# Spectral mixing in 128-column matmuls: both parts of a complex weight per matmul, the two products joined after the transfer

## The chip, the cores and the metric

One Trainium2 chip, all 8 of its cores, each on 2 of the 16 images; the cores exchange nothing. The time is the device time of the slowest core, in microseconds (us). Engines in the rows: PE is TensorE's matmuls, PEld its weight loads, DVE is VectorE, ACT is ScalarE, POOL is GpSimd, SP is SyncE, which issues most DMAs (SPq).

## The reference, cut to what matters

```python
x = x + _L0_conv_ref(_gn(x), w1_re, w1_im, w2_re, w2_im)
x = x + _L1_conv_ref(_gn(x), ...)      # 1x1 and 7x7 convolutions, 8x8 patch FFTs, norm, gate, projection

def _L0_conv_ref(x, w1_re, w1_im, w2_re, w2_im):   # x: 16 x 32 x 128 x 128, here 2 images a core
    w1, w2 = w1_re + 1j * w1_im, w2_re + 1j * w2_im
    x_ft = jnp.fft.rfft2(x, axes=(-2, -1))
    top = jnp.einsum('bixy,ioxy->boxy', x_ft[:, :, :32, :32], w1)
    bot = jnp.einsum('bixy,ioxy->boxy', x_ft[:, :, -32:, :32], w2)
    ...                                            # placed into zeros, then irfft2
```

Only 64 x 32 modes of each image are kept, and at each of them a 32 x 32 complex matrix mixes the channels. Those matrices are 16 MB of float32 in all, and every core reads the whole of them.

## The kernel before

The program is one straight line of instructions for each engine, tied by semaphores. In order of time:

Stage 1 (about 0 to 45 us). The two images are transformed into spectra by matmuls; the mean and deviation of the group norm are folded in. The result is XS.

Mixing (about 45 to 95 us). The modes are cut into CHUNKS = 4 chunks. `load_weights` (L491) brings a chunk's weights Wm in four DMAs of 1 MB, by part (real or imaginary) and half (which four of the eight kx of a group of partitions), in pieces of 2 KB. `act_bd` and `dve_bd` copy XS into a block-diagonal matrix bd, twice: `by_re` to multiply the real parts, and `by_im`, the same data turned by i (real and imaginary rows exchanged, one negated), to multiply the imaginary ones. `pe_mix` (L920) takes, for each mode pair, a block of 32 columns of bd as the stationary operand (PEld) and streams 64 columns of Wm (two modes of 32 output channels), one matmul for each part, both added up in the same PSUM bank. Four groups g write four quarters of the partitions. A float32 matmul stands in the trace as two pairs of a weight load and a matmul, so that a chunk has 256 pairs, and a part and half of it has 64. Ahead of two of the last chunk's parts stand `pe_warm` matmuls of 128 columns, which compute nothing that is used.

`act_y` and `dve_y` copy a chunk's two banks to ys, and `store_spectra` (L500) sends them to DRAM in eight DMAs of 32 KB: six from SP's queue, two from POOL's. On SP the stores stand behind all the weights and two loads of `basis`; those of the last chunk wait only for its copies.

After mixing. TensorE makes the first taps of another table (`pe_taps`, with warm matmuls between). SP issues the loads of tables and small_w, waits until every store has landed, and then fetches one image's spectrum into Y (`sp_spectra`, L422), after it the image x1n, more of `basis`, and the 2 MB table toep. `pe_rows(0)` (L692) waits for Y and turns it back along the rows: four banks of 64 pairs. `pe_cols` follows, DVE adds x (L1333), ACT squares, the next group norm is computed, and the normalised image is split in two float16 tiles: ACT makes xh (L1078), DVE and POOL make xl (L1390, L578), after DVE has normalised the image in two halves (L1382, `dve_normal`). SP moves the splits into xs, for which all that follows waits (the second part of the network, some 225 us, for both images). `pe_rows(1)` for the other image's spectrum, fetched into the same Y once `pe_rows(0)` is done, runs beside this.

SP executes its DMA issues in the order in which they are written; a wait there holds everything behind it. The same holds for each engine.

Of the kernel before, what the change touches and what calls it, by code (L numbers as in the profile page):

```python
# [34 lines left out]
B = BATCH // NCORES  # L35
# [3 lines left out]
NKY = 2 * M1  # L39
BANK = 512  # L40
# [71 lines left out]
WARM = (8, 10, 5, 18, 13, 12, 4)  # L112
# [11 lines left out]
TABLES = [int(n) for n in np.cumsum([0, 4 * HL * HQ // 2, 2 * W, 2 * PP, P, PP, P])]  # L124
# [18 lines left out]
def dft_constants():  # L143
# [63 lines left out]
    pair = np.kron(np.ones((2, 1)), np.eye(PP))  # L207
    f32 = np.float32
# [3 lines left out]
                                  inv2.reshape(P, 2 * PP), avg4, pair, fold], 1).astype(f32),  # L212
# [5 lines left out]
def build(nc, x, x_by_row, mix_w, w1x1, taps_qk, toep_v, small_w,  # L218
          fh, gw, tables, basis, tapscale, ident, out):

    spectra = nc.dram_tensor("spectra", [2, M1 // 4, 2 * 4, B, KX * C], F32).ap()
    rows_dram = nc.dram_tensor("rows_dram", [P, 4 * BANK], F32).ap()
    ctx = ExitStack()
    with ctx:
# [10 lines left out]
        eh_sb, cw_sb, inv_sb, avg4_sb, pair_sb, fold_sb = (tables_sb[:, a:z] for a, z in zip(TABLES, TABLES[1:]))  # L235
# [9 lines left out]
        Wm = [sb(early, f"Wm{n}", [P, 2, KX, QH, C]) for n in range(CHUNKS - 1)]  # L245
# [4 lines left out]
        Wm.append(sb(early, f"Wm{CHUNKS - 1}", [P, 2, KX, QH, C]))  # L250
# [19 lines left out]
        ys = [sb(early, f"ys{n}", [P, 2, 2, K8, C]) for n in range(CHUNKS)]  # L270
# [13 lines left out]
        bd1 = sb(early, "bd1", [P, KX, 2, QH, 4, 2 * B])  # L284
# [4 lines left out]
        bd = [sb(early, "bd0", [P, KX, 2, QH, 4, 2 * B]), bd1]  # L289
# [57 lines left out]
        y_out = sem("y_out"); y_out_pool = sem("y_out_pool")  # L347
# [34 lines left out]
        BD_ACT, BD_DVE = (2, 3), (22, 9)  # L382
# [11 lines left out]
        def x_split(t):  # L394

            src = x1n[:, :].rearrange("p (r w) -> p r w", w=W)
            n, h = PS - PAD, PB // 2
            return ([(t[:, 0, :, PAD:PS], src[:, :, 0:n])] +
                    [(t[:, a:z, :, :].rearrange("p t r c -> p r t c"),
                      src[:, :, PS * a - PAD:PS * z - PAD].rearrange("p r (t c) -> p r t c", c=PS))  # L400
                     for a, z in ((1, h), (h, XL_SPLIT), (XL_SPLIT, PB))] +
                    [(t[:, PB, :, 0:PAD], src[:, :, W - PAD:W])])

# [87 lines left out]
        def load_weights(sp, n):  # L491

            for part in range(2):
                for half in range(2):
                    ks = slice(K8 // 2 * half, K8 // 2 * (half + 1))
                    into, weights = (w.rearrange("p r (g k) q o -> p r g k (q o)", g=GRP)[:, part, :, ks]
                                     for w in (Wm[n], mix_w[n]))
                    sp.dma_start(into, weights).then_inc(wm_in[n][part][half], 16)

        def store_spectra(eng, n, groups, stored):  # L500


            j, hf = CHUNK[n]
            eng.wait_ge(y_act, n + 1)
            eng.wait_ge(y_dve, n + 1)
# [96 lines left out]
        def _(pool):  # L602
# [5 lines left out]
            nc.gpsimd.memset(bd[0][:, :, :, :, :, :], 0.0).then_inc(bd_zero, 1)  # L608
# [4 lines left out]
            pool.wait_ge(s1_row_dft, 8 * B)  # L613
            pool.wait_ge(s1_sq, B - 1)
            nc.gpsimd.memset(bd[1][:, :, :, :, :, :], 0.0).then_inc(bd_zero, 1)
# [76 lines left out]
        def pe_rows(i):  # L692
# [3 lines left out]
            pe.wait_ge(y_in, 16 * (i + 1))  # L696
# [3 lines left out]
            for f in range(4):  # L700
                for o in range(8):
# [161 lines left out]
        def pe_body(b, last_image):  # L863
# [13 lines left out]
            for part in range(2):  # L877
                pe_v(b, part)
                pe_warm(WARM[6] * part, 0)
                pe_inv(b, 6 + part)  # L880
            pe_warm(WARM[6], 0)
# [14 lines left out]
            for u in range(3, UNITS):  # L896
                if u == len(V_BANK) and last_image:
                    pe_warm(WARM[5], 6)
# [21 lines left out]
        def pe_mix(n):  # L920
# [48 lines left out]
        def _(pe):  # L969
# [7 lines left out]
            pe_warm(WARM[0], 7)  # L977
# [4 lines left out]
            pe.wait_ge(y_act, CHUNKS)  # L982
            pe.wait_ge(y_dve, CHUNKS)
            pe_taps(range(EARLY_T // 2))
            pe_warm(WARM[3], 0)
# [13 lines left out]
            pe_warm(WARM[4], 7)  # L999
# [15 lines left out]
        def act_stage1(act, i):  # L1015
# [12 lines left out]
            for half in range(2):  # L1028
                if half == 1 and i == B - 1:
                    act.wait_ge(bd_zero, 1)  # L1030
                    act.wait_ge(s1_XS, 2 * i + 1)
                    for k in (2, 3):
                        src, by_re, _ = bd_parts(0, k)
                        nc.scalar.copy(by_re[:, :, :, :, i], src[:, :, :, :, i]).then_inc(bd_act, 1)
# [138 lines left out]
        def bd_parts(n, k):  # L1173
# [4 lines left out]
            by_re, by_im = (bd[n % 2][rows, :, v, :, k, :].rearrange("p x q (r b) -> p q x r b", r=2) for v in range(2))  # L1178
            return src, by_re, by_im
# [14 lines left out]
        def act_bd(act, n):  # L1194

            bd_ready(act, n)
            for k in range(3):
                src, by_re, _ = bd_parts(n, k)
                nc.scalar.copy(merged(by_re), merged(src)).then_inc(bd_act, 1)

        def y_rows(n, qp):

            return ys[n][:, qp], bank[(2 * n + qp) % 4][:, :].rearrange("p (k q c) -> p q k c", k=K8, q=2)

        def act_y(act, n):

            act.wait_ge(mixed, 2 * n + 1)
            o, i = y_rows(n, 0)
# [9 lines left out]
        def _(act):  # L1218
# [8 lines left out]
            for n in range(CHUNKS):  # L1227
                if n + 1 < CHUNKS:
                    act_bd(act, n + 1)
                act_y(act, n)  # L1230
# [32 lines left out]
        def dve_stage1(dve, i):  # L1263
# [34 lines left out]
            for k in (1, 2, 3, 0):  # L1298
                if k == 0:
                    dve.wait_ge(s1_dc, i + 1)  # L1300
                dve_bd_image(dve, i, k, i == 0 or k < 2)

        def dve_bd_image(dve, i, k, by_re_too):

            src, by_re, by_im = bd_parts(0, k)
            if by_re_too:
                nc.vector.tensor_copy(by_re[:, :, :, :, i], src[:, :, :, :, i]).then_inc(bd_dve, 1)
            nc.vector.tensor_copy(by_im[:, :, :, 1, i], src[:, :, :, 0, i]).then_inc(bd_dve, 1)
            nc.vector.tensor_scalar(by_im[:, :, :, 0, i], src[:, :, :, 1, i], -1.0, None, ALU.mult).then_inc(bd_dve, 1)

        def dve_bd(dve, n):

            bd_ready(dve, n)
            src, by_re, _ = bd_parts(n, 3)
# [310 lines left out]
```

## Time and profile before

| what | us |
|---|---|
| median of 3 runs | 386.93 (385.29 to 388.44) |
| span of the profiled execution, slowest core (core 6) | 384.9 |
| spans of the other cores | 377.0 to 381.3 |
| TensorE busy on that core | 303.8 (79%) |
| DMA packets of that core | 34364, 55.50 MB |

The profile is of one execution, its slowest core. The page has its span from the first to the last instruction; the three measured times lie 0.4 to 3.5 us above that span. Idle time in square brackets is that of the engine just before the row, with what ended it; "issue" there means that the profile shows nothing that the engine waited for.

### The profile page before, as it was taken

How to read it: one execution, taken by the hardware profiler on the slowest of the kernel's cores; microseconds unless marked ns; L12 is line 12 of the kernel's file. 1: busy time of each engine (PE TensorE's matmuls, PEld its weight loads, DVE VectorE, ACT ScalarE, POOL GpSimd, SP SyncE). 2: the span in 40 equal slices, each digit the busy share in tenths (PEclk: the TensorE clock that was granted, in tenths of full speed). 3: DMA queues.
4: the chain of work that ended last, by engine and by line, in shares of the span. 5: the costliest groups of instructions: out<-in, count | busy, mean ns of one | idle time of the engine just before them, and what ended most of it. 6: DMA issues, size and time to landing. Idle time of an engine off the chain costs nothing.

```text
span 384.9 us, 9982 instructions; the slowest of 8 cores (377.0 to 384.9 us)
## 1 busy us (share of the span) xinstructions
PE 303.8 (79%) x4420; PEld 222.3 (58%) x4420; DVE 172.2 (45%) x309; ACT 174.4 (45%) x306; POOL 49.3 (13%) x46
## 2 busy tenths in 40 slices
PE   0989536449844994799969999985789999998894
PEld 0957436338844694755547555653575558654563
DVE  0965603302200672512437165879550349265933
ACT  1474501200222693546664626853454677524531
POOL 4000401101100055000000000815004000001400
PEclk9989966758965998569995999999959999999998
DMA  7999999951599539905791340006974541400026
GB/s 163 315 284 323 321 311 301 273 151 32 123 230 238 221 72 177 215 15 119 177 209 33 83 139 0 2 0 133 187 197 118 123 116 35 97 14 0 2 58 161
DMA packets 34364, 55.50 MB, mean 144 GB/s; under 512 B 4104, under 2 KB 18440, under 8 KB 33288
## 3 DMA queue, kind: packets, MB, share of 16 engines
q1 hardware_dynamic: 33776, 54.46, 55.0%
q8 instruction: 35, 0.57, 0.6%
q0 software_dynamic: 256, 0.26, 0.3%
q10 hardware_dynamic: 288, 0.13, 0.1%
q14 instruction: 9, 0.07, 0.1%
HBM read 33.47 MB, written 6.29 MB: 103 GB/s over the span
## 4 chain that ended last, share of the span: by engine, by line
PE 60%; issue 10%; DMA 8%; ACT 7%; DVE 5%; SPq 5%; POOL 3%; DVEq 0%; ACTq 0%; POOLq 0%
PE bank L765 23%; PE bank L938 6%; PE bank L755 5%; PE bank L663 5%; PE bank L724 4%; SPq L434 4%; DMA xs<-xl 4%; PE bank L820 3%; PE bank L857 3%; POOL xl L578 3%; PE bank L676 2%; DMA xt<-in_x_by_row 2%; ACT xh L1078 2%; PE bank L703 2%; PE bank L918 2%
## 5 line engine op out<-in xcount | busy, mean ns | idle before, releaser
L765 PE MATMUL bank<-xk,T 128*64 128x256 f32 x768 | 99.7, 414 | 2.5 <-ACT xk L1094 1.7
L765 PEld LDWEIGHTS bank<-xk,T 128*64 128x64 f32 x768 | 57.2, 143 | 45.3 <-issue 14.5
L1131 ACT ACTIVATE qks<-bank 64x512 f32<-64x512 f32 x64 | 37.9, 592 | 36.4 <-PE bank L765 36.0
L755 PE MATMUL bank<-w,xs 96*128 96x48 f16 x1088 | 38.8, 198 | 15.4 <-DMA xs<-xl 11.2
L755 PEld LDWEIGHTS bank<-w,xs 96*128 96x128 f16 x1088 | 36.8, 106 | 19.1 <-DMA xs<-xl 11.9
L1408 DVE TENSOR_TENSOR qks<-qks 128x512 f32<-128x512 f32 x32 | 20.5, 687 | 56.6 <-DMA qks<-qks 56.6
L1400 DVE COPY xk<-bank 128x480 f32<-128x480 f32 (+1 forms) x52 | 31.1, 624 | 29.3 <-PE bank L755 26.8
L1094 ACT ACTIVATE xk<-bank 128x480 f32<-128x480 f32 x60 | 32.8, 572 | 22.0 <-PE bank L755 21.4
L938 PE MATMUL bank<-Wm,bd 128*32 128x64 f32 x1024 | 24.1, 274 | 23.5 <-issue 21.5
L938 PEld LDWEIGHTS bank<-Wm,bd 128*32 128x32 f32 x1024 | 22.3, 147 | 25.2 <-issue 22.8
L599 POOL TENSOR_TENSOR o_sb<-o_sb,tmp 128x1024 f32<-128x1024 f32 x5 | 14.6, 2950 | 148.3 <-DVE tmp L1485 148.3
L663 PE MATMUL bank<-fh_sb,xt 128*128 128x128 f32 x128 | 18.1, 313 | 9.5 <-DMA xt<-in_x_by_row 9.5
L663 PEld LDWEIGHTS bank<-fh_sb,xt 128*128 128x128 f32 x128 | 17.8, 229 | 9.4 <-issue 9.4
L1333 DVE SCALAR_TENSOR_TENSOR x1n<-bank,x1n 128x512 f32<-128x512 f32 x16 | 11.0, 690 | 27.2 <-PE bank L724 27.2
L857 PE MATMUL bank<-tmp,small_w_sb 64*128 64x256 f32 x128 | 18.8, 417 | 4.9 <-DVE x1c L1432 4.4
L918 PEld LDWEIGHTS bank<-ident_sb 128*128 128x128 f32 x164 | 20.2, 201 | 3.2 <-issue 3.1
L918 PE MATMUL bank<-ident_sb 128*128 128x128 f32 x164 | 22.0, 290 | 0.0
L703 PE MATMUL bank<-tables_sb,Y 128*32 128x64 f32 x512 | 13.3, 281 | 10.4 <-issue 5.9
L1325 DVE COPY ys<-bank 128x512 f32<-128x512 f32 x4 | 2.8, 692 | 39.4 <-PE bank L938 39.4
L1168 ACT ACTIVATE tmp<-bank 128x512 f32<-128x512 f32 x16 | 9.3, 597 | 22.3 <-PE bank L842 22.3
L1209 ACT COPY ys<-bank 128x512 f32<-128x512 f32 x4 | 2.3, 586 | 37.7 <-PE bank L938 37.7
L703 PEld LDWEIGHTS bank<-tables_sb,Y 128*32 128x32 f32 x512 | 12.8, 190 | 10.7 <-issue 10.6
(107 smaller groups left out, 380.5 us busy)
## 6 DMA issues: line engine op xcount, KB each, us to landing
Wm<-in_mix_w SPq DMA_DIRECT2D x16, 1024.0 KB, 19.1
xt<-in_x_by_row SPq DMA_DIRECT2D x8, 512.0 KB, 10.3
x1n<-in_x SPq DMA_DIRECT2D x8, 512.0 KB, 10.0
qks<-qks SPq DMA_DIRECT2D x64, 64.0 KB, 2.0
qks<-qks SPq DMA_DIRECT2D x32, 128.0 KB, 2.3
out_y<-x1c SPq DMA_DIRECT2D x32, 128.0 KB, 2.3
xs<-xh SPq DMA_DIRECT2D x12, 272.0 KB, 6.4
basis<-in_basis SPq DMA_DIRECT2D x4, 784.0 KB
```

The lines of the kernel that those rows point to most:

```text
L434: sp.dma_start(xs[s * C:(s + 1) * C, a:z, PAD + hl * HQ:PAD + (hl + 1) * HQ, :], src[hl * C:(hl + 1) * C, a:z, :, :]).then_inc(xs_in[hl], 16)
L663: last = nc.tensor.matmul(bank[f % 4][:, c * P:(c + 1) * P], xt[i][:, 4 * f + c, :], fh_sb[:, :], start=True, stop=True)
L703: last = nc.tensor.matmul(bank[ROW_BANK[f]][32 * s:32 * s + 32, o * 64:(o + 1) * 64], Y[:, :, 8 * f + o], eh_sb[:, s * 64:(s + 1) * 64], s ...
L755: last = nc.tensor.matmul(bank[PW_BANK[r % 4]][:, k * GC:(k + 1) * GC], xs[:, p, PS * rb:PS * rb + WR, :].rearrange("k r c -> k (r c)"), w ...
L765: last = nc.tensor.matmul(bank[to][64 * e:64 * e + 64, i * NP:(i + 1) * NP], T[:, g * GC + ch, t, :], xk[:, ch, :, t:t + PB].rearrange("p ...
L857: last = nc.tensor.matmul(bank[PJ_BANK[jc % 2][s]][:, 0:NP], projw_sb[half, e * P:(e + 1) * P], tmp[jc % 2][half, :].rearrange("p (j e n) ...
L918: nc.tensor.matmul(bank[to][:, 0:P], ident_sb[:, :], ident_sb[:, :], start=True, stop=True)
L938: last = nc.tensor.matmul(bank[m % 4][32 * g:32 * g + 2 * MIX, k * 2 * C:(k + 1) * 2 * C], bd[n % 2][:, K8 * g + k, part, 2 * qp:2 * qp + ...
L1094: nc.scalar.activation(o, i, ACT.Copy).then_inc(pw_act, 1)
L1131: last = nc.scalar.activation(dst[e][u % RING][64 * e:64 * e + 64], bank[4 + ty][64 * e:64 * e + 64, :], ACT.Copy)
L1400: nc.vector.tensor_copy(o, i).then_inc(pw_dve, 1)
L1408: last = nc.vector.tensor_tensor(KS[e][u % RING], QQ[e][u % RING], KS[e][u % RING], ALU.mult)
```

## The change

A matmul of the mixing now streams 128 columns: the real and the imaginary part of the weight side by side, against one copy of the inputs. The two products land in different columns of a bank, and are not added there. ys and the spectra in DRAM have both (NPART = 2). When an image's spectrum is fetched back, the product with the imaginary part comes in two more DMAs into Y_im, with real and imaginary rows exchanged, and DVE joins them: Y = sign * Y_im + Y, in two pieces of 8 and 24 channels (`dve_join`). `pe_rows` waits for the pieces instead of for the DMA.

With it: the weights lie in DRAM so that a part and half is 8 KB in one piece per partition, and come by half, then part; a half's matmuls start when both of its parts are there; each of a chunk's halves and mode pairs has a bank of its own, so that ACT and DVE each copy two banks for a chunk (before, one); `by_im` and its copies are gone, ACT fills two quarters of bd and DVE two; both bd tiles are zeroed at the start; the warm matmuls inside the mixing (10 and 5) are gone; the join of image 0 stands on DVE ahead of the additions of x, that of image 1 between the two halves of `dve_normal`.

```diff
 def pe_mix(n):
             if n >= 2:
-                pe.wait_ge(y_act, n - 1)
-                pe.wait_ge(y_dve, n - 1)
-            for part in range(2):
-                for half in range(2):
-                    if n == CHUNKS - 1 and part == half:
-                        pe_warm(WARM[1 + part], 7)
+                pe.wait_ge(y_act, 2 * (n - 1))
+                pe.wait_ge(y_dve, 2 * (n - 1))
+            for half in range(2):
+                for part in range(NPART):
                     pe.wait_ge(wm_in[n][part][half], 16)
-                    for qp in range(2):
-                        m = 2 * n + qp
-                        for k in range(K8 // 2 * half, K8 // 2 * (half + 1)):
-                            for g in range(GRP):
-                                last = nc.tensor.matmul(
-                                    bank[m % 4][32 * g:32 * g + 2 * MIX, k * 2 * C:(k + 1) * 2 * C],
-                                    bd[n % 2][:, K8 * g + k, part, 2 * qp:2 * qp + 2].rearrange("p q k m -> p (q k m)"),
-                                    Wm[n][:, part, K8 * g + k, 2 * qp:2 * qp + 2].rearrange("p q o -> p (q o)"),
-                                    start=(part == 0 and k == 0), stop=(part == 1 and k == K8 - 1))
-                        if part == 1 and half == 1:
-                            last.then_inc(mixed, 1)
+                for qp in range(2):
+                    for k in range(K8 // 2):
+                        for g in range(GRP):
+                            last = nc.tensor.matmul(
+                                mix_bank(n, half, qp)[32 * g:32 * g + 2 * MIX, k * 4 * C:(k + 1) * 4 * C],
+                                bd[n % 2][:, K8 * g + K8 // 2 * half + k, 2 * qp:2 * qp + 2].rearrange(
+                                    "p q k m -> p (q k m)"),
+                                Wm[n][:, :, half, g, k, 2 * qp:2 * qp + 2].rearrange("p r q o -> p r (q o)"),
+                                start=True, stop=True)
+                last.then_inc(mixed, 1)
...
 def load_weights(sp, n):
-            for part in range(2):
-                for half in range(2):
-                    ks = slice(K8 // 2 * half, K8 // 2 * (half + 1))
-                    into, weights = (w.rearrange("p r (g k) q o -> p r g k (q o)", g=GRP)[:, part, :, ks]
-                                     for w in (Wm[n], mix_w[n]))
-                    sp.dma_start(into, weights).then_inc(wm_in[n][part][half], 16)
+            for half in range(2):
+                for part in range(NPART):
+                    sp.dma_start(Wm[n][:, part, half], mix_w[n, :, part, half]).then_inc(wm_in[n][part][half], 16)
...
 def store_spectra(eng, n, groups, stored):
-                    eng.dma_start(spectra[j, hf * QH + q:(hf + 1) * QH:2, :, :, g * K8 * C:(g + 1) * K8 * C].rearrange(
-                        "q m b e -> (m b) q e"), ys[n][at:at + MIX, :, q].rearrange("p u k c -> p u (k c)")
-                        ).then_inc(stored, 16)
+                    eng.dma_start(spectra[n, :, q:QH:2, :, :, g * K8 * C:(g + 1) * K8 * C
+                                          ].rearrange("r q m b e -> (m b) (r q) e"),
+                                  ys[n][at:at + MIX, :, :, q].rearrange("p r u k c -> p (r u) (k c)")).then_inc(stored, 16)
...
 def sp_spectra(sp, i):
             if i > 0:
                 sp.wait_ge(s1_filled, 4 * i)
-            sp.dma_start(Y[:, :, :], spectra[:, :, :, i].rearrange("j q m e -> (j q m) e")).then_inc(y_in, 16)
+                sp.wait_ge(y_joined, 2 * i)
+            sp.dma_start(Y[:, :, :], spectra[:, 0, :, :, i].rearrange("n q m e -> n (q m) e")).then_inc(y_in, 16)
+            for r in range(2):
+                sp.dma_start(Y_im[r:P:2, :, :], spectra[:, 1, :, 1 - r::2, i].rearrange("n q k e -> n (q k) e")
+                             ).then_inc(y_in, 16)
...
 def pe_rows(i):
-            pe.wait_ge(y_in, 16 * (i + 1))
+            pe.wait_ge(y_joined, 2 * i + 1)
...
             for f in range(4):
+                if f == 1:
+                    pe.wait_ge(y_joined, 2 * i + 2)
...
+        def dve_join(dve, i):
+            settle(dve)
+            dve.wait_ge(y_in, 48 * (i + 1))
+            for a, z in ((0, 8), (8, C)):
+                nc.vector.scalar_tensor_tensor(Y[:, :, a:z], Y_im[:, :, a:z], sign_sb[:, :], Y[:, :, a:z],
+                                               ALU.mult, ALU.add).then_inc(y_joined, 1)
...
             dve_taps(dve, T_DVE)
+            dve_join(dve, 0)
             for f in range(8):
                 dve_cols(dve, 0, 0, f)
             dve_stats(dve, 0, 0)
             dve_gn(dve, 0, 0)
             dve_std(dve, 0, 0)
             dve_normal(dve, 0, 0, 1)
+            dve_join(dve, 1)
             dve_normal(dve, 0, 0, 0)
```

## Rows read from the trace of the kernel before

**Rows 1.** Page, busy time (share, instructions); packets of queue q8, MB, share.

```profile
PE 303.8 (79%) x4420; PEld 222.3 (58%) x4420; DVE 172.2 (45%) x309; ACT 174.4 (45%) x306; POOL 49.3 (13%) x46
q8 instruction: 35, 0.57, 0.6%
```

**Rows 2.** Timeline of PE, 44 to 124: start, us, instruction, count [idle before, releaser].

```profile
45.01 1.87 PE L938 MATMUL bank<-Wm,bd 128*32 128x64 f32 x117 [1.96 <-ACT bd L1199]
52.52 3.64 PE L938 MATMUL bank<-Wm,bd 128*32 128x64 f32 x128 [5.64 <-issue]
57.62 3.64 PE L938 MATMUL bank<-Wm,bd 128*32 128x64 f32 x128 [1.46 <-issue]
...
79.80 3.64 PE L938 MATMUL bank<-Wm,bd 128*32 128x64 f32 x128 [5.28 <-issue]
85.99 0.64 PE L938 MATMUL bank<-Wm,bd 128*32 128x64 f32 x12 [2.56 <-issue]
86.56 3.63 PE L918 MATMUL bank<-ident_sb 128*128 128x128 f32 x20
90.13 2.89 PE L938 MATMUL bank<-Wm,bd 128*32 128x64 f32 x192
92.94 1.38 PE L918 MATMUL bank<-ident_sb 128*128 128x128 f32 x10
```

**Rows 3.** Tile Wm, window 59.3 to 59.6, its last two loads: issues; landing.

```profile
L498 SPq DMA_DIRECT2D Wm<-in_mix_w x2: 1068/2546/4025, 58.4 to 59.5; - x2
DMA to landing us min/median/max: 15.7/17.4/19.1
```

**Rows 4.** DMA queues, window 44 to 96: packets, MB, share.

```profile
q8 instruction: 9, 0.15, 1.1%
```

**Rows 5.** Windows: length, busy (instructions) of each engine, PE clock, DMA share, GB/s.

```profile
24.00:56.00 32.00, 22.05 (x373) 18.74 (x374) 15.59 (x41) 12.18 (x19) 4.02 (x2) 0.87 1.01 311
78.00:82.00 4.00, 2.20 (x84) 2.21 (x88) 0.00 (x0) 0.00 (x0) 0.00 (x0) 0.59 0.80 233
84.00:96.00 12.00, 9.36 (x298) 8.70 (x298) 2.52 (x8) 0.59 (x1) 1.00 (x2) 0.79 0.13 30
108.00:120.00 12.00, 5.41 (x199) 5.30 (x203) 0.00 (x0) 2.12 (x4) 0.00 (x0) 0.64 0.99 216
124.00:128.00 4.00, 4.00 (x13) 3.05 (x12) 1.80 (x5) 1.26 (x3) 0.00 (x0) 0.69 0.93 356
```

**Rows 6.** The chain that ended last, 84 to 140: start, us, what.

```profile
95.42 0.70 DVE ys L1325
...
98.41 3.19 DMA spectra<-ys
101.61 6.92 DMA Y<-spectra
...
108.66 4.78 PE bank L703 x174
113.44 5.93 issue
```

**Rows 7.** Timeline, all engines, from 134.

```profile
136.27 1.39 DVE L1382 TENSOR_SCALAR x1n<-x1n,gst 128x2144 f32<-128x2144 f32 x1
...
138.73 1.30 DVE L1382 TENSOR_SCALAR x1n<-x1n,gst 128x1952 f32<-128x1952 f32 x1 [1.07 <-ACT xh L1078]
...
140.07 5.44 DVE L1390 TENSOR_TENSOR xl<-x1n,xh 128x160 f16<-128x160 f32 x3
...
141.17 4.62 POOL L578 TENSOR_TENSOR xl<-x1n,xh 128x1024 f16<-128x1024 f32 x2 [2.52 <-ACT xh L1078]
```

**Rows 8.** Line 1333: DVE's three-operand instruction, ns min/median/max.

```profile
L1333 DVE SCALAR_TENSOR_TENSOR x1n<-bank,x1n x16: 679/691/692, 125.1 to 250.1; 128x512 f32<-128x512 f32 x16
```

**Rows 9.** Landing of the two fetches of Y, then of toep.

```profile
DMA to landing us min/median/max: 6.9/8.9/10.9
...
DMA to landing us min/median/max: 25.9/25.9/25.9
```

More of the change, by code:

```diff
@@ L39 @@
 NKY = 2 * M1
+NPART = 2
 BANK = 512
@@ L111 @@
 OUT_PARTS = 4
-WARM = (8, 10, 5, 18, 13, 12, 4)
+WARM = {"mix": 8, "spectra": 18, "xs": 13, "gate": 12, "inverse": 4}
 TAPS = TAP * TAP
@@ L121 @@
 T_ACT = [f for f in range(T_FILLS) if f not in T_DVE]
-TABLES = [int(n) for n in np.cumsum([0, 4 * HL * HQ // 2, 2 * W, 2 * PP, P, PP, P])]
+TABLES = [int(n) for n in np.cumsum([0, 4 * HL * HQ // 2, 2 * W, 2 * PP, P, PP, P, 1])]
 SMALL_W = [int(n) for n in np.cumsum([0, C16, C16, 2 * P, 1])]
@@ L244, in build @@
         early = ExitStack()
-        Wm = [sb(early, f"Wm{n}", [P, 2, KX, QH, C]) for n in range(CHUNKS - 1)]
+        after_weights = ExitStack()
+        sb(after_weights, "under_Y_im", [P, 2 * P * C + P * C])
+        Y_im = sb(after_weights, "Y_im", [P, KX, C])
+        after_weights.close()
+        Wm = [sb(early, f"Wm{n}", [P, 2, 2, GRP, K8 // 2, QH, C]) for n in range(CHUNKS - 1)]
         squares = ExitStack()
@@ L268, in build @@
         first.close()
-        ys = [sb(early, f"ys{n}", [P, 2, 2, K8, C]) for n in range(CHUNKS)]
+        ys = [sb(early, f"ys{n}", [P, NPART, 2, 2, K8, C]) for n in range(2)]
         def sb_basis(stack, n):
@@ L283, in build @@
         after_mix.close()
-        bd1 = sb(early, "bd1", [P, KX, 2, QH, 4, 2 * B])
+        ys += [sb(early, f"ys{n}", [P, NPART, 2, 2, K8, C]) for n in range(2, CHUNKS)]
         XS = sb(early, "XS", [P, M1 // 4, 2, KX, 2, B])
@@ L288, in build @@
         before_last.close()
-        bd = [sb(early, "bd0", [P, KX, 2, QH, 4, 2 * B]), bd1]
+        bd = [sb(early, f"bd{n}", [P, KX, QH, 4, 2 * B]) for n in range(2)]
         stage1 = ExitStack()
@@ L402, in x_split, with mix_bank @@
                     [(t[:, PB, :, 0:PAD], src[:, :, W - PAD:W])])
+        def mix_bank(n, half, qp):
+            return bank[4 * (n % 2) + 2 * half + qp]
         def settle(eng):
@@ L606, in _ @@
             pool.wait_ge(ones_set, 3)
-            nc.gpsimd.memset(bd[0][:, :, :, :, :, :], 0.0).then_inc(bd_zero, 1)
+            for n in range(2):
+                nc.gpsimd.memset(bd[n][:, :, :, :, :], 0.0).then_inc(bd_zero, 1)
             for i in range(B):
@@ L878, in pe_body @@
                 pe_v(b, part)
-                pe_warm(WARM[6] * part, 0)
+                pe_warm(WARM["inverse"] * part, 0)
                 pe_inv(b, 6 + part)
-            pe_warm(WARM[6], 0)
+            pe_warm(WARM["inverse"], 0)
             pe.wait_ge(summed, b * 7 + 7)
@@ L1177, in bd_parts @@
             src = XS[rows, hf * QH:(hf + 1) * QH, j]
-            by_re, by_im = (bd[n % 2][rows, :, v, :, k, :].rearrange("p x q (r b) -> p q x r b", r=2) for v in range(2))
-            return src, by_re, by_im
+            return src, bd[n % 2][rows, :, :, k, :].rearrange("p x q (r b) -> p q x r b", r=2)
         def merged(a):
@@ L1196, in act_bd, with y_rows, act_y @@
             bd_ready(act, n)
[L1197 to L1208, printed above, removed]
+            for k in range(2):
+                src, dst = bd_parts(n, k)
+                nc.scalar.copy(merged(dst), merged(src)).then_inc(bd_act, 1)
+        def y_rows(n, half, qp):
+            return (ys[n][:, :, qp, :, K8 // 2 * half:K8 // 2 * (half + 1)],
+                    mix_bank(n, half, qp)[:, :].rearrange("p (k r q c) -> p r q k c", k=K8 // 2, r=NPART, q=2))
+        def act_y(act, n, half):
+            act.wait_ge(mixed, 2 * n + half + 1)
+            o, i = y_rows(n, half, 0)
             nc.scalar.copy(o, i).then_inc(y_act, 1)
@@ L1229, in _ @@
                     act_bd(act, n + 1)
-                act_y(act, n)
+                for half in range(2):
+                    act_y(act, n, half)
             act_taps(act, [f for f in T_ACT if f < EARLY_T])
@@ L1297, in dve_stage1, with dve_y @@
             dve.wait_ge(bd_zero, 1)
[L1298 removed]
+            for k in (1, 2, 3, 0) if i == 0 else (1, 0):
                 if k == 0:
                     dve.wait_ge(s1_dc, i + 1)
[L1301 to L1309, printed above, removed]
+                src, dst = bd_parts(0, k)
+                nc.vector.tensor_copy(dst[:, :, :, :, i], src[:, :, :, :, i]).then_inc(bd_dve, 1)
         def dve_bd(dve, n):
             bd_ready(dve, n)
[L1314 to L1325 removed]
+            for k in range(2, 4):
+                src, dst = bd_parts(n, k)
+                nc.vector.tensor_copy(merged(dst), merged(src)).then_inc(bd_dve, 1)
+        def dve_y(dve, n, half):
+            dve.wait_ge(mixed, 2 * n + half + 1)
+            o, i = y_rows(n, half, 1)
+            nc.vector.tensor_copy(o, i).then_inc(y_dve, 1)
+        def dve_join(dve, i):
[4 more added lines that the diff above has]
+                                               ALU.mult, ALU.add).then_inc(y_joined, 1)
         def dve_cols(dve, b, d, f):
@@ L1549, in _ @@
                     dve_taps16(dve)
-                dve_y(dve, n)
+                for half in range(2):
+                    dve_y(dve, n, half)
             dve_taps(dve, T_DVE)
+            dve_join(dve, 0)
             for f in range(8):
```

48 lines of the change are left out of this document (19 added, 29 removed).

## The prediction

> **What bounds the kernel now.** I read first the timeline of TensorE through the mixing, then the landings of the weights, then what else moved in the idle times.
>
> The mixing is 1024 pairs, and they come in a pattern that the program doesn't have: 117 pairs, then five times about 128, then 12, with 1.5 to 5.6 us of idle between, all put down to "issue" [rows 2]. The program waits every 64 pairs, at the parts of the weights; a wait for weights would end at a multiple of 64, and 117 is none. Nor are the weights late. The last of them are issued at 59.5 and land at most 19.1 later, at 78.6 [rows 3], while TensorE mixes on until 95.4 [rows 2, 6], stands idle once more for 2.56 us at 83.4, and runs warm pairs for 5.0 [rows 2].
>
> What comes every 128 pairs is the program itself. Queue q8 moves 35 packets of 16.3 KB, and TensorE has 4420 weight loads and 4420 matmuls [rows 1]: one packet for 253 of its instructions, or, with the waits that stand alone among them, for about 256, which are 128 pairs. Nine such packets fall into the mixing [rows 4]. So TensorE stands still until its next block of instructions has come, behind a DMA share of 1.0 of weights [rows 5]. From one such resumption to the next it takes 5.1 us (52.5 to 57.6), then 22.2 for three (to 79.8, 7.4 each), then 6.2 (to 86.0) [rows 2], while 128 pairs themselves take 3.6 at most.
>
> Up to 95.4, then, the mixing is bound by the count of TensorE's instructions, not by their columns and not by the weights. Behind it the chain is plain: the last copy of ys, six stores, their landing, Y fetched (6.9), the rows with a stall of the same kind in their midst (5.9) [rows 6], and on through the normalisation.
>
> **Part by part.** *Instructions.* 512 pairs instead of 1024, and 30 warm pairs less. A pair of 64 columns takes 28.4 ns at the lower clock (3.64 for 128) and 15.1 at the full one (2.89 for 192) [rows 2]. Doubled columns make that 56.9 and 30.1, if the columns are what is paid for; both clocks give nearly the ratio of two, which speaks for it. So TensorE's work in the mixing stays the same, and there are half as many blocks to wait for.
>
> *New course of the mixing.* Nothing ahead of it changes on TensorE, so the first break is again after 117 pairs, and ends again at 52.5. That bound makes the earlier start (bd is filled sooner) worth nothing. A block of 128 wide pairs takes 3.9 us at full clock, 7.3 at half, about what it takes to fetch one (5.1 to 7.4): 52.5 to 59.8 to 67.1, the third then meets the last chunk's weights. Even at 8.6 for each block the third begins at 69.7 and the fourth, with the last 11 pairs, is there at 78.3. So the last landing, 78.6, decides. 64 wide pairs follow it: 1.9 to 3.6 us; I take 3.6, since TensorE has idled before. The mixing ends at 82.2 instead of 95.4. Of the 13.2 us gained 5.0 are the warm pairs (3.63 and 1.38), which ran after the weights were there; the rest is stalls and pairs that now lie ahead of the landing.
>
> *Copies.* 16 copies of a bank instead of 8, at 0.70 on DVE [rows 6]. The last half's two run side by side on two engines: 0.7 after the last pair, as now. The others stand beside TensorE. DVE's and ACT's copies into bd get fewer, and nobody waits for them now either.
>
> *Stores.* As many DMAs, each of 64 KB instead of 32. Now it takes 5.5 us from the end of the last copy (96.1) to the last landing (101.6) [rows 6], at a DMA share of 0.13 before [rows 5]. Then it starts at 82.9, when basis still moves, with three chunks' stores behind it: 1.2 MB, some 4 us at 300 GB/s. So 5.5 to 8 us; I take 6.7, and 89.6.
>
> *Y and its join.* The fetch takes 6.9 now [rows 6], with tables and small_w ahead of it. Half a megabyte more costs 1.7 us at 311 GB/s and 2.4 at 216 [rows 5]; I take 1.7, so Y and Y_im are there at 98.2. The first join has 256 elements a partition. The same instruction takes 0.69 for 512 [rows 8], so 0.35, and some 0.1 to start TensorE. The second piece (768 elements, 1.04) hides behind the first bank, which takes 1.75 (64 pairs of 4.78/175). The rows start at 98.7 against 108.66: 10.0 us gained.
>
> *Rows.* They take 13.2 us with the stall of 5.9, which I leave in [rows 6]. 1024 pairs' instructions less, 60 of the warm pairs and about 8 new waits make 1076, four blocks and 52: the block boundary moves 26 pairs to the rear in the rows and doesn't leave them. If the fetch of that block came sooner after its request, up to 5.9 would be gained; under x1n's and basis' traffic it takes as long as now. So 0, range -5.9 to +1.
>
> *Second join.* It stands in DVE's queue between the halves of dve_normal, and ACT, POOL and SP's moves of xs hang on what follows. It takes 1.4 (1024 elements). DVE idles there for 1.07 now (137.66 to 138.73), so dve_normal's second half moves by 0.35. DVE's xl then ends at 145.86 instead of 145.51, against POOL's 145.79 [rows 7]: 0.1 on the path; without that cover it would be 1.4. It also waits for Y_im of image 1. Today the second fetch of Y lands 10.9 after its issue, right behind toep, which takes 25.9 [rows 9]. By my sum it lands near 125.5, and the join is reached near 127.8: 2.3 us of cover. TensorE's second pe_rows, which waits for it, has cover until xs has landed, more than 10 us later.
>
> The sum: 10.0 - 0.1 - 0.3 for what the later stages' block boundaries may cost by their shift = 9.6 us.
>
> The Trainium skill names the blocks: "Runtime: NRT & Kernel Launch", section "Instruction fetch mechanics", has refills in blocks of 256 instructions (16 KiB), which the trace's packets bear out; but it also says that crossing a block is mostly hidden, since instructions are issued more slowly than they are filled. By that rule the idle times would come from elsewhere, and halving the instructions would give none of them back: the second rival's time, 385.3. The breaks at 117 and every 128 pairs speak against it.
>
> **The rivals.**
>
> *The weights land later (slower).* The place is the DMA stretch up to the last landing, now 311 GB/s in pieces of 2 KB [rows 5]. The pieces become 8 KB. Other loads in pieces of 8 KB (basis) and 16 KB (x1n) go at 233 and 216 GB/s [rows 5]. If the weights went at 233, their 16.8 MB would take 72 us instead of 54, all would be 18 later, and the kernel 8.4 slower: 395. It decides from 9.6 us on, which is 264 GB/s. Against it: toep, in pieces of 16 KB to all 128 partitions as the weights, goes at 356 [rows 5]; basis fills 98 partitions and x1n 32 for each DMA. The weights resemble toep in partitions, and basis in that each row of DRAM is read by a quarter. Chance 0.13.
>
> *The idle times aren't the blocks'.* Then the stalls stay, and what is gained is 5.0 of warm pairs, less 1.2 (stores), 1.7 (Y_im), 0.5 (join): 385.3. Only a cause unseen in the trace, which strikes every 128 pairs, could do this. 0.05.
>
> *A block takes longer to come behind packets of 8 KB.* At 12 us for a block, the fourth would come at 88.5, the mixing end at 88.8, and 6.6 of the gain be lost: 383.9. Behind x1n's pieces of 16 KB one took 9.5: the boundary before the stall in the rows lies 128 pairs earlier, 46 pairs after 108.66, so at 109.9, and the stall ends at 119.4 [rows 6]. That is somewhat more than behind 2 KB, not a multiple. 0.08.
>
> *The second join waits for its transfer.* If toep and the bytes ahead of it took 15% longer, Y_im would land some 2 us past its cover and hold dve_normal by 2 to 5: 379.3 to 382.3. 0.08.
>
> **How the numbers follow.** The profiled execution has a span of 384.9; the three times lie 0.4 to 3.5 above it, the median 2.0. The change touches nothing before the first or after the last instruction, so I take the 9.6 off the median too: 386.9 - 9.6 = 377.3. The forecast has 0.66. Its own bounds: stores and Y at their worst take 2 off, the last half at full clock gives 1.7, and weights at 356 GB/s instead of 311 would land 6.8 sooner, of which block fetches let perhaps 3 through. That makes 372.5 to 380. Up to the rivals at 383.9 and 385.3 the range is 372.5 to 385.5; the slower rival (0.13) and a tail of 0.05 stay outside. One per cent, 3.9 us, is about what a measurement of this kernel can tell from no change; faster than 383.1 come the forecast, the late join and a little of the rest, 0.77; slower than 390.8 only the first rival with most of its chance, 0.11; between, 0.12.
>
> **What would show it.** The mixing in 512 pairs with breaks after 117 and then every 128, the last pairs right after the last landing near 78.6, and its end near 82. Last store landed near 90, rows from about 99, still with a stall of some 6, dve_normal ten earlier than 136.3. Wrong would be: weights landing after 85, breaks of more than 9 us, or DVE idle at the second join. A span shorter by less than 6 with the mixing over at 82 would mean that the transfers behind it gave the gain back.

## The result, and the profile after

The changed kernel takes 395.33 us (394.62 to 396.16, 4 runs) against 386.44 of the kernel before (4 runs): ratio 1.0228, 95% interval 1.0166 to 1.0289. It is slower by 2.3%, where 2.5% faster was forecast. A ratio, here and below, is taken over executions in the chip's fast state alone, while a median is over all of them, so the two can differ by a few tenths of a per cent. The span of its slowest core, core 1, is 393.1; the other cores have 387.2 to 392.6.

The mixing first, which the prediction worked out. The timeline of TensorE, as in [rows 2]:

```profile
42.31 8.33 PE L948 MATMUL bank<-Wm,bd 128*32 128x128 f32 x243
52.95 5.95 PE L948 MATMUL bank<-Wm,bd 128*32 128x128 f32 x126 [2.31 <-issue]
61.54 0.73 PE L948 MATMUL bank<-Wm,bd 128*32 128x128 f32 x15 [2.64 <-issue]
66.18 3.64 PE L948 MATMUL bank<-Wm,bd 128*32 128x128 f32 x64 [3.91 <-DMA Wm<-in_mix_w]
74.85 3.64 PE L948 MATMUL bank<-Wm,bd 128*32 128x128 f32 x64 [5.02 <-DMA Wm<-in_mix_w]
```

512 pairs. The break after 117 isn't there on this core (its block came in time), those after 245 and 373 are (243 and 243 + 126; a few records are missing), and from 66 on TensorE waits for weights, by name, where before it waited for "issue". The last 64 pairs take 3.64 at the lower clock. The mixing ends at 78.5; before, at 95.4.

Then the chain that ended last, as in [rows 6]; start, us, what:

```profile
78.55 0.70 DVE ys L1326
...
82.40 4.37 DMA spectra<-ys
...
88.06 24.16 DMA Y_im<-spectra
...
112.94 5.51 PE bank L716 x201
118.45 6.27 issue
...
127.68 17.51 DMA Y_im<-spectra
...
145.30 1.41 DVE Y L1333 x2
146.71 3.15 DVE x1n L1391
149.88 3.50 DVE xl L1399 x3
```

The stores have landed at 86.8 instead of 101.6: 14.8 us gained, more than the 12.0 forecast. The next row takes it all back. From the first issue (86.8) Y and Y_im need 25.4 us, where Y needed 6.92 [rows 6], and the rows start at 112.9 instead of 108.7. The second fetch, issued at 126.5, lands at 145.2, and now DVE waits for it in its join, between the halves of dve_normal. So the kernel is 4.3 us behind the one before when the rows start, 5.5 when dve_normal starts (141.79 against 136.27) and 7.6 when xl is done (153.38 against 145.79); the span is 8.2 longer.

What the DMA engines did meanwhile, by windows of the changed kernel; the last two columns are the DMA share and GB/s:

```profile
92.00:104.00 12.00, 0.00 (x0) 0.00 (x0) 0.00 (x0) 0.00 (x0) 0.00 (x0) 0.56 1.03 161
104.00:112.00 8.00, 0.00 (x0) 0.00 (x0) 0.00 (x0) 0.00 (x0) 0.00 (x0) 0.50 1.05 225
...
134.00:144.00 10.00, 8.59 (x145) 7.28 (x144) 5.45 (x17) 7.94 (x18) 1.81 (x7) 0.81 0.25 95
```

and the queues from 134 to 144, packets, MB, share of 16 engines; below it all packets from 126 to 132.5, with their sizes:

```profile
q1 hardware_dynamic: 237, 0.93, 24.1%
...
DMA packets 58, 0.68 MB, mean 105 GB/s; under 512 B 5, under 2 KB 5, under 8 KB 5
```

From 134 to 144 nothing but the second fetch is under way, someone waits for it, and yet the engines are busy for a quarter: 95 GB/s, with 237 packets of 4 KB. A quarter of 16 engines is 4, and 4 is the leading dimension of the changed fetch: `spectra[:, 0, :, :, i]` as `n (q m) e`, with n the four chunks, which are no longer at one pitch with q, since the part lies between. Before, `j q m` were one dimension of 128. The Trainium skill states just this rule: "DMA: Bandwidth & Descriptors", section "Why a DMA increments its semaphore by 16 and not by 1", has a DMA run on the largest count up to 16 that divides the slowest dimension on both sides. With 4 on the DRAM side that is 4 engines, and the trace agrees (0.25).

The second line shows what the slow fetch does to the others. The second spectrum's fetch is issued at 126.5, but nearly all packets up to 132.5 are above 8 KB, so they are toep's and not its own, and these too come at a quarter of the engines' time (25.5%). toep needs 42.0 us from its issue at 92.0 where it needed 25.9 [rows 9]. That fits a remainder of toep on the few engines that the first fetch had kept busy, with the second fetch queued behind it there.

### The profile page after: what moved, and what is told of

The parts are those of the page before. It is cut to its first block, busy times and chain, and to the rows that moved or that the text cites. A ratio compares the mean times of both kernels' runs of the same rounds, so it can differ in the third digit from the quotient of the medians.

```text
span 393.1 us, 8884 instructions; the slowest of 8 cores (387.2 to 393.1 us)
## 1 busy us (share of the span) xinstructions
PE 304.8 (78%) x3878; PEld 221.8 (56%) x3878; DVE 169.9 (43%) x280; ACT 175.0 (45%) x307; POOL 44.8 (11%) x46
## 4 chain that ended last, share of the span: by engine, by line
PE 50%; DMA 24%; SPq 7%; DVE 7%; issue 5%; ACT 5%; POOL 1%; DVEq 0%; ACTq 0%; POOLq 0%
PE bank L778 22%; DMA Y_im<-spectra 11%; DMA Wm<-in_mix_w 7%; PE bank L768 5%; SPq L451 5%; PE bank L674 5%; PE bank L833 3%; DMA xs<-xl 3%; PE bank L870 3%; PE bank L687 2%; PE bank L716 2%; PE bank L737 2%; PE bank L842 2%; DMA xt<-in_x_by_row 1%; POOL xl L591 1%
## 5 line engine op out<-in xcount | busy, mean ns | idle before, releaser
L768 PEld LDWEIGHTS bank<-w,xs 96*128 96x128 f16 x1088 | 36.0, 105 | 18.4 <-DMA xs<-xl 9.9
L948 PE MATMUL bank<-Wm,bd 128*32 128x128 f32 x512 | 22.3, 349 | 13.9 <-DMA Wm<-in_mix_w 8.9
L716 PEld LDWEIGHTS bank<-tables_sb,Y 128*32 128x32 f32 x512 | 13.2, 182 | 31.7 <-issue 29.1
L948 PEld LDWEIGHTS bank<-Wm,bd 128*32 128x32 f32 x512 | 20.3, 142 | 15.6 <-issue 15.4
L870 PE MATMUL bank<-tmp,small_w_sb 64*128 64x256 f32 x128 | 19.8, 434 | 4.9 <-DVE x1c L1441 4.4
L737 PE MATMUL bank<-tables_sb,qks 128*128 128x256 f32 x64 | 18.8, 449 | 1.1 <-ACT qks L1062 1.1
L931 PEld LDWEIGHTS bank<-ident_sb 128*128 128x128 f32 x134 | 17.8, 214 | 3.0 <-issue 2.9
L931 PE MATMUL bank<-ident_sb 128*128 128x128 f32 x134 | 19.2, 304 | 0.0
L1062 ACT ACTIVATE qks<-bank 128x256 f32<-128x256 f32 x8 | 4.2, 623 | 32.9 <-PE bank L716 32.9
```

The costliest lines, as they stand in the source:

```text
L716: last = nc.tensor.matmul(bank[ROW_BANK[f]][32 * s:32 * s + 32, o * 64:(o + 1) * 64], Y[:, :, 8 * f + o], eh_sb[:, s * 64:(s + 1) * 64], s ...
L737: last = nc.tensor.matmul(bank[COL_BANK[f % 2]][:, r * 256:(r + 1) * 256], rows_sb[q // 8][:, q % 8].rearrange("p l o -> p (l o)"), cw_sb[ ...
L768: last = nc.tensor.matmul(bank[PW_BANK[r % 4]][:, k * GC:(k + 1) * GC], xs[:, p, PS * rb:PS * rb + WR, :].rearrange("k r c -> k (r c)"), w ...
L870: last = nc.tensor.matmul(bank[PJ_BANK[jc % 2][s]][:, 0:NP], projw_sb[half, e * P:(e + 1) * P], tmp[jc % 2][half, :].rearrange("p (j e n) ...
L931: nc.tensor.matmul(bank[to][:, 0:P], ident_sb[:, :], ident_sb[:, :], start=True, stop=True)
L948: last = nc.tensor.matmul(mix_bank(n, half, qp)[32 * g:32 * g + 2 * MIX, k * 4 * C:(k + 1) * 4 * C], bd[n % 2][:, K8 * g + K8 // 2 * half ...
```

## The experiments

Each stands by its ratio to runs of the kernel before on the same chip.

**The kernel before, with a leading dimension of 4 in its fetch.** The same bytes, pieces and instructions; only the address pattern of spectra in DRAM has a gap.

```diff
-    spectra = nc.dram_tensor("spectra", [2, M1 // 4, 2 * 4, B, KX * C], F32).ap()
+    spectra = nc.dram_tensor("spectra", [CHUNKS, 2, QH, 2 * 4, B, KX * C], F32).ap()
-            sp.dma_start(Y[:, :, :], spectra[:, :, :, i].rearrange("j q m e -> (j q m) e")).then_inc(y_in, 16)
+            sp.dma_start(Y[:, :, :], spectra[:, 0, :, :, i].rearrange("n q m e -> n (q m) e")).then_inc(y_in, 16)
```

> The kernel before, with only the layout of the spectra in DRAM changed (chunk outermost, with a gap), so that its fetch of Y has a leading dimension of 4; the bytes are as before. Theory A: the 512 KB take at least 5 us on 4 engines, and those four then hold up x1n, basis and toep: slower by 4 to 10 us, 390 to 396. Theory B: within 1 us of the kernel before.

398.3 us, ratio 1.0332 (1.0257 to 1.0406): 12 us slower, beyond what was expected of it, and enough by itself for a result on the wrong side. Its chain, around the fetch and the stall in the rows:

```profile
101.42 18.30 DMA Y<-spectra
...
124.63 7.95 issue
```

18.3 us for the half megabyte that took 6.92 [rows 6].

**The changed kernel, fetched by rows of one pitch.** The two parts lie side by side for each group of eight kx, so that n, q and m are one dimension again; pieces are 1 KB.

```diff
-    spectra = nc.dram_tensor("spectra", [CHUNKS, NPART, QH, 2 * 4, B, KX * C], F32).ap()
+    spectra = nc.dram_tensor("spectra", [CHUNKS, QH, 2 * 4, B, GRP, NPART, K8 * C], F32).ap()
-            sp.dma_start(Y[:, :, :], spectra[:, 0, :, :, i].rearrange("n q m e -> n (q m) e")).then_inc(y_in, 16)
+            sp.dma_start(Y[:, :, :].rearrange("p (g k) c -> p g (k c)", g=GRP),
+                         spectra[:, :, :, i, :, 0].rearrange("n q m g e -> (n q m) g e")).then_inc(y_in, 16)
...
-                sp.dma_start(Y_im[r:P:2, :, :], spectra[:, 1, :, 1 - r::2, i].rearrange("n q k e -> n (q k) e")
+                sp.dma_start(Y_im[r:P:2, :, :].rearrange("p (g k) c -> p g (k c)", g=GRP),
+                             spectra[:, :, 1 - r::2, i, :, 1].rearrange("n q k g e -> (n q k) g e")
...
-        ys = [sb(early, f"ys{n}", [P, NPART, 2, 2, K8, C]) for n in range(2)]
+        ys = [sb(early, f"ys{n}", [P, 2, 2, NPART, K8, C]) for n in range(2)]
...
```

> The changed kernel with the spectra in DRAM laid out so that the two parts lie side by side for each group of eight kx, and the fetches of an image's spectrum have 128 (Y) and 64 (Y_im) rows as their leading dimension instead of the four chunks, in pieces of 1 KB instead of 4. The kernel before with a leading dimension of 4 and the same bytes as always has meanwhile taken 12 us more, its Y 18 us from issue to rows instead of 7. Theory A (the fetch runs on 4 of the 16 DMA engines and holds up the loads behind it): Y and Y_im land 8 to 11 us after issue instead of 25, rows start at 95 to 99, the second join waits for nothing, 376 to 380 us. Theory B (the bytes make it late): landing beyond 105 still, 388 or more.

380.22 us, ratio 0.9807 (0.9745 to 0.9868), at the upper end of what theory A expected. The bytes are those of the changed kernel, so theory B falls. Its timeline of TensorE on its slowest core:

```profile
76.40 3.64 PE L948 MATMUL bank<-Wm,bd 128*32 128x128 f32 x64 [6.84 <-DMA Wm<-in_mix_w]
...
102.02 5.30 PE L716 MATMUL bank<-tables_sb,Y 128*32 128x64 f32 x201 [10.10 <-DVE Y L1333]
...
131.51 6.10 PE L716 MATMUL bank<-tables_sb,Y 128*32 128x64 f32 x256 [0.28 <-DVE Y L1333]
```

The rows start at 102.0 on this core and at 93.6 to 97.2 on the other seven; the second join waits for nothing. The slowest core is outside theory A's 95 to 99: its last fetch lands 12.6 us after its issue, those of the others 6.3 to 7.3 after theirs.

**The changed kernel's own layout, fetched by chunk.** The experiment above changed the pieces and the stores too. Here the layout and the 4 KB pieces are the changed kernel's, and each fetch is four DMAs:

```diff
-            sp.dma_start(Y[:, :, :], spectra[:, 0, :, :, i].rearrange("n q m e -> n (q m) e")).then_inc(y_in, 16)
+            for n in range(CHUNKS):
+                sp.dma_start(Y[32 * n:32 * n + 32, :, :], spectra[n, 0, :, :, i].rearrange("q m e -> (q m) e")
+                             ).then_inc(y_in, 16)
...
```

> The changed kernel with its own layout in DRAM and its 4 KB pieces, but each of the three fetches of an image's spectrum cut into four DMAs, one for each chunk, whose leading dimension is 32 or 16 rows instead of 4 chunks. It parts the number of engines from e5_fetch_16's other changes (1 KB pieces, stores of 2 KB pieces). If the count of engines is the cause: the last of the 12 lands 11 to 14 us after the first issue (9 more issues at 0.5 us are in it), rows start at 98 to 102, the second join waits for nothing, 379 to 385 us, 10 or more below the changed kernel. If the layout or the size of the pieces is the cause: no better than the changed kernel's 395.

381.53 us, ratio 0.9852 (0.9779 to 0.9925). Neither layout nor pieces, then, but what the leading dimension is. Its chain between the stores and the rows ends with

```profile
96.84 2.50 DMA Y_im<-spectra
```

the last of the 12, 2.5 us after its issue and 10.0 after the first (89.4). One thing was not as expected: the second join still waits for its transfer, by 1.3 to 3.3 us on the eight cores. On the slowest core:

```profile
132.12 1.42 DVE L1335 SCALAR_TENSOR_TENSOR Y<-Y_im,tables_sb,Y 128x256 f32<-128x256 f32 x2 [2.50 <-DMA Y_im<-spectra]
```

Its twelve issues take from 112.8 to 119.6, behind toep, which lands at 127.5. So this version repairs the first fetch, and the second in part. In time the two versions are not apart by more than their intervals.

**Nothing beside the fetch, on few engines and on many.** SP waits for the first spectrum before it issues x1n and what follows:

```diff
             sp_spectra(sp, 0)
+            sp.wait_ge(y_in, 48)
             sp_x(sp, 0, 0)
```

In the changed kernel as it is:

> The changed kernel as it is, with its fetches on few engines, and the same wait: x1n, basis and toep only when the first spectrum has landed. It parts the fetch's own slowness from what it does to the loads behind it. Theory A with four engines moving 1 MB at 25 GB/s each: 10.5 us at least, about 12 from issue to landing instead of 25, so rows start near 99; the loads behind come 10 us later than before, x1n near 112, toep near 128. Time 383 to 389, faster than the changed kernel by 6 to 12. If the four engines alone aren't the cause, the landing stays at 20 us or more.

393.19 us, ratio 1.0186 (1.0128 to 1.0245), where 383 to 389 was expected. The step that it was made for came in part: the landing is 10 us earlier, but 15.4 after the first issue and not 12, and the rows start at 101.8 to 105.6 and not near 99. The time did not follow. In its chain the first fetch takes 14.2 us from its last issue instead of 24.2, so 10 of the 25 us were other loads on the same engines:

```profile
90.67 14.17 DMA Y_im<-spectra
...
118.72 26.81 DMA Y_im<-spectra
...
145.62 1.41 DVE Y L1334 x2
```

The second fetch now comes when toep, held back, is still on its way, runs on into the moves of xs, and ends where it ended before, at 145.5; DVE stands idle for it at the second join for 12.3 us on this core and 5.8 to 11.7 on the others. Its window from 92 to 103, with the first fetch alone, shows the same quarter (share, GB/s at the end):

```profile
92.00:103.00 11.00, 1.49 (x51) 1.36 (x47) 1.38 (x2) 1.20 (x2) 0.00 (x0) 0.79 0.25 90
```

In the kernel with the fetch by rows of one pitch:

> e5_fetch_16 with one wait more on SP: the image x1n, and basis and toep behind it, are issued only when the first image's spectrum (Y and Y_im) has landed. In e5_fetch_16 the last of the three fetches lands 7 to 13 us after its issue, with x1n's 16 KB pieces on the same engines. If they hold it up: it lands within 5 to 6 us, the rows start 2 to 5 us earlier; x1n then lands near 108, before the column stage needs it, and the time falls by 2 to 4 us to 376 or so. Rival: what is held back is late in its turn (toep and the second fetch land 5 us later, the second join waits) and the time stays or rises.

377.93 us, ratio 0.9802 (0.9756 to 0.9848), the same as without the wait (0.9807), where 2 to 4 us less was expected. The last of the three lands 4.7 us after its issue instead of 12.6 on the slowest core:

```profile
90.17 4.73 DMA Y_im<-spectra
```

On the other cores it had taken 6 to 7, so there was less to gain than the slowest core showed. The rival came true in a small way: on three of the eight cores the second join waits, by 0.2 to 1.0 us.

**Twice the instructions, the same data.** As the fetch by rows of one pitch, but each 128-column matmul is two of 64:

```diff
+                            for part in range(NPART):
                                 last = nc.tensor.matmul(
-                                mix_bank(n, half, qp)[32 * g:32 * g + 2 * MIX, k * 4 * C:(k + 1) * 4 * C],
...
-                                Wm[n][:, :, half, g, k, 2 * qp:2 * qp + 2].rearrange("p r q o -> p r (q o)"),
+                                    Wm[n][:, part, half, g, k, 2 * qp:2 * qp + 2].rearrange("p q o -> p (q o)"),
```

> As e5_fetch_16, but the mixing in 1024 pairs of 64 columns instead of 512 of 128; the data, the DMAs, the banks, the copies and the joins are the same. If the mixing is bound by how fast TensorE's blocks of instructions come (the prediction): breaks every 128 pairs again, mixing over at 86 to 90 instead of 78, time 8 to 11 us above e5_fetch_16. If it is bound by the weights' landing or the columns: within 1 us of e5_fetch_16.

387.61 us, ratio 1.0015 (0.9983 to 1.0048), against 0.9807 with 512 pairs: 2.1% or 8.0 us by the ratios, 7.4 by the medians, for the same columns, from the same weights, between the same DMAs. Its timeline of TensorE has the old pattern back:

```profile
43.53 2.29 PE L949 MATMUL bank<-Wm,bd 128*32 128x64 f32 x117
50.23 3.47 PE L949 MATMUL bank<-Wm,bd 128*32 128x64 f32 x127 [4.41 <-issue]
58.44 3.77 PE L949 MATMUL bank<-Wm,bd 128*32 128x64 f32 x127 [4.74 <-issue]
65.66 3.66 PE L949 MATMUL bank<-Wm,bd 128*32 128x64 f32 x128 [3.46 <-issue]
...
89.30 0.52 PE L949 MATMUL bank<-Wm,bd 128*32 128x64 f32 x17 [1.76 <-issue]
```

and eight packets of q8 in the mixing (43 to 90),

```profile
q8 instruction: 8, 0.13, 1.2%
```

where five come with 512 pairs. In the kernel before, too, one packet of q8 goes with one stall: six windows of its mixing, each ending where TensorE resumes, hold exactly one each, and so does the stall in the rows. The last of the six, 83.5 to 86:

```profile
q8 instruction: 1, 0.02, 2.7%
```

The count of instructions sets the time, then, and the packets come with the stalls: these are the blocks of instructions.

**The kernel before without the 15 warm matmuls in the mixing.** `WARM = (8, 0, 0, 18, 13, 12, 4)`.

> The kernel before without the 10 and 5 warm matmuls inside the mixing. The prediction's term: they lie on the path with 5.0 us, so up to 5.0 faster, 382. Rival: they pay for themselves by the clock, since the 256 pairs behind them then take 7.3 us at the lower clock instead of 4.0 at the full one: 1.7 faster or none, 385 to 387.

Ratio 1.0007 (0.9959 to 1.0054): none of the 5.0 us. The rival's time was right, but its reason is not what the profile shows. The last pairs of the mixing on the slowest core, at a granted clock of 0.81 and a DMA share of 0.17 (86 to 94):

```profile
85.66 2.41 PE L938 MATMUL bank<-Wm,bd 128*32 128x64 f32 x127 [1.46 <-issue]
89.60 2.31 PE L938 MATMUL bank<-Wm,bd 128*32 128x64 f32 x128 [1.53 <-issue]
93.60 0.46 PE L938 MATMUL bank<-Wm,bd 128*32 128x64 f32 x13 [1.70 <-issue]
```

The 256 pairs take 4.7 us and not 7.3, which is 18 ns a pair, where the lower clock has 28.4 and the full one 15.1. What has come in place of the warm pairs is waiting: 4.7 us in three stalls, where rows 2 of the kernel before have none behind its first warm pairs. Blocks come every 3.9 to 4.0 us here (85.66, 89.60, 93.60), and nearly as often in the version above with 1024 pairs, which has no warm pairs in its mixing either (81.18, 85.20, 89.30). In the kernel before, 298 pairs, warm ones included, run from 85.99 to 95.35, which is 4.0 us for 128. By this estimate the warm pairs cost nothing because TensorE would otherwise wait for its instructions. This run's profile is of one of its longer executions (391.48 us), so the sizes are a hint and not a measurement.

**The kernel before with weights in pieces of 8 KB.**

```diff
-    mix_w = mix_w.reshape(2, 2, C, C, 4, 2, QH, KX).transpose(0, 5, 4, 2, 1, 7, 6, 3).reshape(CHUNKS, P, 2, KX, QH, C)
+    mix_w = mix_w.reshape(2, 2, C, C, 4, 2, QH, GRP, 2, K8 // 2).transpose(0, 5, 4, 2, 1, 8, 7, 9, 6, 3).reshape(
+        CHUNKS, P, 2, 2, GRP, K8 // 2, QH, C)
...
+                    sp.dma_start(Wm[n][:, part, half], mix_w[n, :, part, half]).then_inc(wm_in[n][part][half], 16)
```

> The kernel before with the weights in DRAM and in Wm laid out as in the changed kernel, so that each of the 16 loads has pieces of 8 KB instead of 2; nothing else. In the changed kernel the last weights landed at 73.4 to 75.3 against 77.4 to 80.4. If the piece does that: landings 4 to 5 us earlier here too. If the mixing is bound by instruction blocks, the time stays within 2 us of the kernel before; if by the weights, it falls by 4 to 5.

384.19 us, ratio 0.9929 (0.9891 to 0.9967): 2.7 us, between the two cases. The last weights land at 70.8 to 73.6 on the eight cores, earlier as expected. The window 24 to 56 of it, to be read against 311 GB/s in [rows 5]:

```profile
24.00:56.00 32.00, 23.99 (x373) 19.80 (x374) 14.81 (x41) 12.23 (x18) 4.02 (x2) 0.75 0.98 334
```

The larger pieces move faster, not slower. Why a mixing that waits for instruction blocks gains from it is not shown; the blocks may come sooner when the loads are over sooner, but nothing here tries that.

**The best version.** The one with the fetch and the wait of above, and warm matmuls where TensorE waits for the last half's weights:

```diff
             for half in range(2):
+                if n == CHUNKS - 1 and half == 1:
+                    pe.wait_ge(y_act, 5)
+                    pe_warm(16, 0)
                 for part in range(NPART):
```

> e8_fetch_16_alone with 16 warm matmuls ahead of the last half's weights, while TensorE waits for them. In e5_fetch_16 the last 64 pairs take 3.64 us, at the lower clock, after 6.8 us of idle time. If the warm pairs keep the clock: 1.9 to 2.3, 1.3 to 1.7 us less than e8_fetch_16_alone. Rival: the warm pairs bring the next block of instructions forward, or run on past the landing: no gain.

374.82 us, ratio 0.9713 (0.9675 to 0.9751), against 0.9802 (0.9756 to 0.9848) without them. The last half takes 2.3 us instead of 3.6, as its chain shows:

```profile
71.95 5.04 PE bank L932 x32
76.99 2.29 PE bank L952 x64
```

That is 1.3 of the 3.1 us between the medians; the tap matmuls right behind run faster as well (64 in 2.26 us instead of 3.57), but they were not on the chain, and where the rest comes from stays open.

## Why the prediction was wrong, step by step

**The failed step** is in "Y and its join": "Half a megabyte more costs 1.7 us at 311 GB/s and 2.4 at 216". I priced bytes at a rate of all 16 engines, both ends of the range included, and put Y and Y_im at 98.2, 8.6 us after the issue. The diff changes the address pattern of the fetch too, from one dimension of 128 to 4 by 32, and that puts it on 4 engines, 90 to 95 GB/s: 25.4 us measured. Of the 17 too many, about 10 are x1n's and the others' packets on those same engines (the wait of the experiment took them away) and the rest is the slow fetch itself. The kernel before with this one pattern loses 12 us. The changed kernel with the pattern repaired, in two different ways, is 1.5 and 1.9% faster than the kernel before instead of 2.3% slower. The rows of the kernel before don't show it, since its fetch leads with 128; the diff did, and the rule of the Trainium skill cited above turns it into a number.

**"By my sum it lands near 125.5"**, for the second fetch, failed for the same cause: 145.2. The rival "the second join waits for its transfer" came true on top, with DVE idle for 2.1 us. Its reason holds in part: toep took 42.0 us instead of 25.9 and stood ahead of the fetch until about 132.5, but not through more bytes ahead of it on all engines, as the rival had it. From 134 on the fetch was alone, and its own four engines took until 145.2.

**The slower rival** gave 395, the measured time, by another mechanism. It had the weights late by 18; the last landed on this core at 74.7, 3.9 earlier than before. Its number is no credit to it.

**The mixing** held. Blocks of instructions bind it, shown by 512 against 1024 pairs; halving them lets the landing decide; 3.6 us for the last half. The mixing was to end at 82.2 and ended at 78.5, because the weights landed sooner, which was in the range but priced at nothing in the sum.

**The warm pairs** were a wrong part of a sum that held. "Of the 13.2 us gained 5.0 are the warm pairs": taken out alone they give nothing (in the profile, stalls of the same length stand in their place), and put where TensorE waits for weights they give time.

**Stores** were to take 6.7 from the last copy to the landing and took 7.5 (79.25 to 86.77), inside the bounds. **Rows** kept their stall, 6.27. **The forecast without the failed step** can be read from the repaired kernel: 377.3 was forecast, 380.2 measured (379.4 by the ratio), still 2 to 3 short; on its slowest core Y_im lands 13.8 us after the first issue beside x1n, against the 8.6 of the sum. **The chances** had a slip: the five that are named (0.66, 0.13, 0.05, 0.08, 0.08) add up to 1.00 and leave nothing for the tail of 0.05.

## What to carry to other kernels

When a change gives a tensor in DRAM a new dimension, write down the leading dimension of each DMA that reads it, on both sides: if it falls from 128 to 4, the transfer runs on a quarter of the engines, and it also holds up what is queued on them (10 of 25 us here, and toep's 42.0 instead of 25.9). A trace shows it as a DMA share stuck near a simple fraction (0.25 here) while someone waits. And where TensorE stands still for "issue" at a steady count of instructions that the program doesn't have, fewer instructions are worth more than fewer columns: some 8 us for 512 pairs here. Before taking out work that computes nothing, ask whether its place would only be filled by such a wait.

## What the runs showed of the hardware that I had not expected

- From 24 to 56 us, with loads in pieces of 8 KB to all 128 partitions, a core moved 323 to 337 GB/s, over all cores of the eight profiled kernels that have such pieces. With pieces of 2 KB it was 302 to 319, over all cores of the other three.
- TensorE waits for its instructions also where the DMA engines are nearly idle: in the stall from 83.5 to 86.0 in the kernel before [rows 2] the DMA share is 0.16, and without warm pairs blocks came every 3.9 to 4.0 us at a share of 0.17, while 128 narrow pairs took 2.3.
- Half of dve_normal takes 1.30 us on DVE alone [rows 7]. In the changed kernel's slowest core, where it came to start after POOL's subtraction had started, the same instruction on the same elements took 3.22:

```profile
146.53 3.60 POOL L591 TENSOR_TENSOR xl<-x1n,xh 128x1024 f16<-128x1024 f32 x2 [2.07 <-ACT xh L1088]
146.63 3.22 DVE L1391 TENSOR_SCALAR x1n<-x1n,gst 128x1952 f32<-128x1952 f32 x1
```

The other cores have the same pattern. In this kernel and in the one fetched by chunk, one of DVE's two instructions here (the join or this half) is 1.9 to 2.1 us longer than usual on seven cores, and on each of them it ran beside POOL's subtraction; on the other nine both have their usual 1.4 and 1.3, and POOL starts only during or after the second. In the changed kernel with the added wait POOL is done before the join starts, or nearly, and both are as usual on all eight cores. The order was never changed by itself, so POOL as the cause is likely and not shown. The chain does not lose the 1.9 us in full: DVE's part of xl behind it then runs without POOL and takes 3.5 instead of 5.4. From the end of dve_normal's first half to the end of xl the changed kernel takes 2.1 us longer than the kernel before.
- Holding other loads back made the first slow fetch 10 us faster and the second 9 us slower: 17.5 us from its last issue before, 26.8 then. A queue that is saved from one collision met the next.
